# Moving nine small statistics buffers behind the large buffers of a graph attention kernel

**Trace summary.** How to read it: one execution, slowest core, us unless ns; L and a number is a source line. 1 busy time by engine, 2 the same in 40 slices (tenths; PEclk the granted TensorE clock), 3 DMA queues, 4 the chain that set the end, 5 groups by cost and what they waited for, 6 DMA issues and landing times.

```text
span 1766.0 us, 46381 instructions
## 1 busy us (share of the span) xinstructions
PE 1752.1 (99%) x14916; PEld 1415.4 (80%) x14916; DVE 1458.5 (83%) x5774; ACT 1300.5 (74%) x5348; POOL 920.3 (52%) x1028
## 2 busy tenths in 40 slices
PE   9999999999999999999999999999999999999997
PEld 8888877777777777777777777777777777777886
DVE  7999688888888888888888888888888888888786
ACT  6877677777777777777777777777777777777775
POOL 4766355555555555555555555555555555555322
PEclk9999999999999999999999999999999999999998
DMA  7677555665666656556566666566666666655452
GB/s 212 165 194 193 145 154 171 184 166 170 172 166 179 173 163 186 161 169 189 157 170 180 161 180 170 162 188 162 170 170 166 182 171 166 181 146 162 131 137 87
DMA packets 216196, 296.34 MB, mean 168 GB/s; under 512 B 57360, under 2 KB 78096, under 8 KB 215952
## 3 DMA queue, kind: packets, MB, share of 16 engines
q1 hardware_dynamic: 181856, 229.66, 46.9%
q10 hardware_dynamic: 34096, 63.71, 13.1%
HBM read 127.40 MB, written 33.68 MB: 91 GB/s over the span
## 4 chain that ended last, share of the span: by engine, by line
PE 95%; ACT 1%; DVE 1%; DMA 1%; SPq 1%; POOL 1%; issue 0%; DVEq 0%; ACTq 0%; POOLq 0%
PE bank_a L491 13%; PE bank_a L492 13%; PE bank_a L490 13%; PE bank_c L490 8%; PE quad L506 8%; PE bank_o L549 7%; PE bank_b L490 7%; PE bank_b L492 7%; PE bank_b L491 7%; PE bank_c L492 7%; PE bank_c L491 7%; ACT pr L739 1%; SPq L413 1%; DMA spread<-row_stats 0%; DMA row_stats<-moments 0%
## 5 line engine op out<-in xcount | busy, mean ns | idle before, releaser
L1196 POOL TENSOR_TENSOR pr<-pr,inv_live 128x512 f32<-128x512 f32 x381 | 451.5, 1199 | 779.6 <-DVE inv_live L1002 779.2
L739 ACT ACTIVATE pr<-a,negmax 128x128 f32<-128x128 f32 x2032 | 791.0, 397 | 1.7 <-DVE negmax L1032 1.7
L1032 DVE CUSTOM_DVE_ANT_0 a<-quad,adj 128x128 f32<-128x128 f32 x2032 | 444.9, 284 | 2.0 <-PE quad L506 1.4
L1015 DVE STREAM_TRANSPOSE blocks<-pr 128x1024 f32<-128x1024 f32 x252 | 313.7, 1245 | 143.4 <-issue 107.9
L739 ACT ACTIVATION_READ_ACCUMULATOR pr<-a,negmax 128x1 f32 x2032 | 396.5, 195 | 0.0
L1041 DVE TENSOR_REDUCE absmax<-a 128x8 f32<-128x1024 f32 x254 | 308.4, 1214 | 0.0
L793 ACT CAST o_hi<-bank_o 128x512 fp32r<-128x512 f32 x126 | 74.1, 588 | 270.7 <-PE bank_o L549 270.7
L490 PE MATMUL bank_c<-w_hi_v,h_hi 128*128 128x512 f32 x512 | 215.0, 420 | 0.0
L492 PE MATMUL bank_c<-w_hi_v,h_lo 128*128 128x512 f32 x512 | 203.6, 398 | 0.0
L491 PE MATMUL bank_c<-w_lo_v,h_hi 128*128 128x512 f32 x512 | 202.0, 395 | 0.0
L491 PE MATMUL bank_a<-w_lo_o,o_hi 128*128 128x512 f32 x500 | 198.7, 397 | 0.0
(11 more groups left out here) (127 smaller groups left out, 3185.8 us busy)
## 6 DMA issues: line engine op xcount, KB each, us to landing
prT<-blocks SPq DMA_DIRECT2D x2012, 64.0 KB, 2.7
xTs<-in_xT SPq DMA_DIRECT2D x62, 512.0 KB, 4.3
rows<-in_x ACTq DMA_DIRECT2D x124, 256.0 KB, 3.9
out<-rows SPq DMA_DIRECT2D x124, 256.0 KB, 4.7
xs<-in_x ACTq DMA_DIRECT2D x59, 512.0 KB, 4.9
spread<-row_stats SPq DMA_DIRECT2D x62, 256.0 KB, 4.5
adjs<-in_adj SPq DMA_DIRECT2D x64, 128.0 KB, 3.9
xs<-in_x SPq DMA_DIRECT2D x5, 512.0 KB, 7.7
```

What stands on the lines that cost most here:

```text
L739: last = nc.scalar.activation(probs_of(b)[:, i, :], scores_of(b)[:, i, :], ACT.Exp, bias=negmax[:, b.parity, i:i + 1], scale=-1.0, accum_o ...
L1015: nc.vector.transpose(blocks[b.parity][:, :, heads, :].rearrange("p j h q -> p h j q"), pr[:, heads, :].rearrange("p h (j m) -> p h j m", ...
L1032: last = nc.vector.tensor_tensor_reduce(out=scores_of(b)[:, i, :], in0=quad[r][:, c, :], in1=adj2[:, b.parity, :], scale=-SCALE, scalar=3. ...
L1196: nc.gpsimd.tensor_tensor(probs_of(b)[:, heads, :], probs_of(b)[:, heads, :], inv_live[:, b.parity, heads].unsqueeze(2).to_broadcast([P, K ...
```

**Old kernel.**

| what | value |
|---|---|
| median of 3 runs | 1764.95 us (1763.13 to 1770.04) |
| the profiled execution, its own time | 1767.77 us |
| its span in the profile | 1766.0 us |
| TensorE (PE) busy | 1752.1 us, 99% of the span |
| PE's weight loads (PEld) busy | 1415.4 us |
| VectorE (DVE) busy | 1458.5 us |
| ScalarE (ACT) busy | 1300.5 us |
| GpSimd (POOL) busy | 920.3 us |
| granted TensorE clock, mean | 0.996 |

**Computes.**

```python
h = jnp.maximum(_layernorm(x, axis=-1), 0.0)          # x: (128, 128, 512)
q, k, v = (split_heads(h @ W.T) for W in (Wq, Wk, Wv))  # 16 heads of 32
a = jnp.einsum('bhnd,bhmd->bhnm', q, k) * 512 ** (-0.5) + (adj + adj)[:, None]
a = jnp.where(jnp.any(a != 0, axis=-1, keepdims=True), a, -jnp.inf)
p = jnp.where(jnp.isnan(softmax(a)), 0.0, softmax(a))
o = jnp.einsum('bhnm,bhmd->bhnd', p, v).transpose(0, 2, 1, 3).reshape(B, N, D)
out = x + o @ Wo.T
```

**Change tried.** The calls that set aside `stats`, `moments` and `varsum`, and those for `negmax`, `absmax`, `sums`, `inv` and `inv_live`, go behind the call for `ident`, so that all small buffers but `consts`, which was last already, come after all large ones. No instruction, shape, wait or order of work differs; the addresses of the buffers from `spread` onwards do.

Sizes in bytes of one partition: `stats` 48, `moments` 64, `varsum` 8; `negmax`, `absmax`, `sums` and `inv_live` 128 each, `inv` 64; `consts` 12; `ident` 512; each of the eight weight buffers, `o_hi` and `o_lo` some multiple of 1,024, as is every other large buffer.

```diff
         rows = sb("rows", [P, 2, D])
         adjs = sb("adjs", [P, SLOTS, N])
         adj2 = sb("adj2", [P, 2, N])
-        stats = sb("stats", [P, 2, 6])
-        moments = sb("moments", [P, BODY, 2])
-        varsum = sb("varsum", [P, 2, 1])
 
         spread = sb("spread", [P, 2, 2, P, 2])
         xTs = sb("xTs", [P, SLOTS, KC, N])
...
         blocks = [sb(f"blocks{i}", [P, Q, HEADS, BLK]) for i in range(2)]
         prT = [sb(f"prT{i}", [P, Q, HEADS, BLK]) for i in range(2)]
+        o_hi = sb("o_hi", [P, KC, N], F32R)
+        o_lo = sb("o_lo", [P, KC, N], F32R)
+        ident = sb("ident", [P, P])
+
+        stats = sb("stats", [P, 2, 6])
+        moments = sb("moments", [P, BODY, 2])
+        varsum = sb("varsum", [P, 2, 1])
         negmax = sb("negmax", [P, 2, HEADS])
         absmax = sb("absmax", [P, 2, HEADS])
         sums = sb("sums", [P, 2, HEADS])
         inv = sb("inv", [P, HEADS])
         inv_live = sb("inv_live", [P, 2, HEADS])
-        o_hi = sb("o_hi", [P, KC, N], F32R)
-        o_lo = sb("o_lo", [P, KC, N], F32R)
-        ident = sb("ident", [P, P])
         consts = sb("consts", [P, 3])
```

**Outcome.** The edit saved 1.6% of the run time.

The median went from 1764.05 us to 1736.81 us. The ratio is 0.984, with a 95% interval of 0.9816 to 0.9865: 1.6% faster. That is inside the range of 1735 to 1772, 2 us above its lower end; the forecast of 1763 us, a gain of 2 us, was 26 us too high.

What follows compares the result with a forecast made beforehand. The prediction took TensorE to bound the kernel throughout. It expected nothing of the large matmuls and 2 us from scores and weighted values: 1764.95 - 2 = 1763 us, between 1735 and 1772.

Steps and rivals of the forecast that it cites:

- TensorE bounds the kernel: Whole kernel: TensorE busy 99% of the span, 95% of the last-ending chain its own work; only matmul cost can change.
- The comparison of key and output matmuls: Large products: key matmuls (shifted moving operand) and output matmuls (shifted stationary) both start 0.234 us apart, so no slower read.
- The 48 large matmuls: Large products of each step, about 11.2 us: nothing expected from them.
- The stage of scores and weighted values: Both operands shifted, 2.11 us a step, about 270 us over 128 steps: left open, 2 us put into the sum.
- The range: Whole kernel time: between 1735 and 1772 us, with chances 0.29 faster, 0.59 no change, 0.12 slower.
- a tenth off the stage of scores: Stage of scores and weighted values: a tenth off would give 27 us, but nothing in the trace says it is there.
- The strongest way to the other side: Large products: each gains 10 ns, about 61 us over 128 steps, ending at 1704 us; chance of faster 0.29.
- The other engines: New addresses colliding with other engines' reads would slow it, 1% being 1782 us; no row seen; chance of slower 0.12.

**Why the working was wrong, though the range held the time.**

The main cause. In a steady step 48 large matmuls of 512 columns follow one another without a gap, each with a new stationary operand. Where the moving and the stationary operand of such a train begin at the same offset within 256 bytes, the train settles into starts 226.7 ns apart; where the offsets differ, single starts are 224 to 241 ns apart, 232 to 235 ns in the mean of a train. Before the change h began 160 bytes further from the weights than now and o 736, neither of them a multiple of 256, so every large matmul had unequal offsets. After it all are equal: a step shrank from 13,520 to 13,260 ns, and 104 equal steps give 27.04 us of the 27.2 us gained. That equality is what counts, and not a multiple of 128 or 256, was shown by shifting weights, h and o all by 32 bytes: that kernel took 1737.1 us, with the same 13,260 ns a step. That the unit is 256 bytes and not 128 is read from the other kernels: the queries stood at 226.7 ns with h brought 256 bytes further from the weights by one padding, and at 231.9 to 232.4 ns with h 128 bytes further.

- **TensorE bounds the kernel, and the change acts only through the cost of a matmul.** Right. TensorE's busy time fell by 28.5 us, with the same number of matmuls, and its share of the chain stayed at 95%.
- **The comparison of key and output matmuls gives no reason to expect anything of a shifted operand.** This is the step that failed. The keys had a shifted moving operand and an unshifted stationary one, the output matmuls the reverse, and both stood at 0.234 us. Equal spacing was read as no cost. But both kinds had unequal offsets, and both were slow: the trace held no large matmul with equal offsets to compare with. In a kernel with the key and output weights shifted instead (1761.35 us), the two kinds are again at 0.233 and 0.235 us. The comparison could have refused a cost of the moving operand alone; it could not refuse a cost of the pair.
- **The 48 large matmuls give nothing.** Wrong by the whole gain: queries gave 80 ns a step, keys 98, output 75, values 7.
- **The stage of scores and weighted values may give something, 2 us in the sum.** It gave nothing: 2114 ns a step in both kernels, and as much with qk, vs and prT shifted by 32 bytes again (1737.12 us in all).
- **The range.** That it held the time is luck. The only gain of this size that the prediction spoke of besides the rival below was 27 us, a tenth off the stage of scores; the 27 us that came are from the large matmuls, of which it expected nothing.
- **The strongest way to the other side: every matmul has a shifted operand, either side costs the same, and each of the 48 gains 10 ns, 61 us in all.** It was the true one in kind. Its 10 ns stood on no row. Measured were (80 + 98 + 75) / 36 = 7.0 ns on the 36 query, key and output matmuls, in 104 steps and not 128. The values hardly gained: they follow the short matmuls of scores and weighted values, their next starts are 240, 235 and 233 ns apart, and they reach 226.7 ns only with their twelfth. The steps of the first graphs and of the last ones use matmuls of 256 columns.
- **The other engines, whose reads might collide with the new addresses.** Shifting every buffer but the weights, h and o by 32 bytes left the step at 13,260 ns. The Trainium skill, on the page "SBUF — State Buffer" under "Who interferes with whom", says that TensorE's read ports are shared with no other engine, and that the moving operand and the weight load have independent ones. The first half agrees with the 13,260 ns of that run. By the second half the offset of one operand against the other should be of no account; here it was worth some 7 ns in a matmul, and the measurement decides.

What stays open is the mechanism within TensorE. The weight loads of the large matmuls last 188 to 190 ns on average in the trace before and 188 to 189 ns in the one after; that the load of the next weights and the reads of the moving operand get in each other's way is a guess that fits, and no run here shows it. Nor is it known what sets how fast a train finds its rhythm: values with equal offsets reach 226.7 ns after five distances where the output train before them was slow (one padding in the old order, 2851 ns for the twelve), and only with the twelfth after the change (2894 ns).

**What to carry to other kernels.**

Where TensorE is the bound, read the distance between the starts of like matmuls in the timeline: a train that repeats one number is in its rhythm, one that wanders (231, 237, 234 ns) is not, and the first thing to compare is the offset of moving and stationary operand, here within 256 bytes. Set small buffers of odd sizes aside last, or pad them, so that all operands have one offset; and count what a padding moves behind it: two paddings meant to shift the key weights alone moved h and o by 128 bytes as well, and the step lost 0.22 us where the key matmuls lost 0.08. And a comparison of two kinds that agree shows that a factor costs nothing only if one of them is free of it.

**What the runs showed of the hardware that was not expected.**

- TensorE's timing is repeatable to the ns: 104 steps of 13,260 ns, with the granted clock at its upper level of 2.4 GHz, while DMAs moved some 170 GB/s and the other engines were busy for 53 to 83% of the span. At that clock 226.67 ns are 544 cycles, 32 more than the 512 columns.
- Equal offsets do not make every matmul faster. In the fifth to eighth step, where queries and keys are made with 256 columns, the matmuls of 256 columns settle at 120 ns with equal offsets and start 115 to 124 ns apart without, 118.7 ns in the mean; the step takes 13,600 ns after the change and 13,593 to 13,594 before. A price on each misaligned read would have had the other sign.
- The size of the difference matters little to the matmul itself: a moving operand 32, 96, 128, 160 or 192 bytes past the stationary one, within 256, gave 232 to 235 ns each time.
